# A two-layer graph network on one core: the order of the linear layer and the scores inside a slot

## The chip, the cores and the metric

The kernel runs on one core of a Trainium2 chip. The metric is the device time of one execution in microseconds; lower is better. A core has a matrix engine (TensorE, PE in the profile), a vector engine (VectorE, DVE), an activation engine (ScalarE, ACT), a general engine (GpSimd, POOL) and a queue that issues transfers (SyncE, SP). Each runs its own list of instructions in order, and they signal each other with semaphores.

## The reference, cut to what matters

There are 32 batch elements of 256 rows with 384 features. Two layers follow each other, and a residual with a last normalisation ends it.

```python
B, S, H, L = 32, 256, 384, 2
for l in range(L):
    u_left  = einsum('bih,bjh->bij', h, h @ W_left[l].T)  / sqrt(H)
    u_right = einsum('bih,bjh->bij', h, h @ W_right[l].T) / sqrt(H)
    u = u_left * triu(adj) + u_right * swapaxes(triu(adj, k=1), 1, 2)
    e = exp(u) * adj
    attention = e / (sum(e, axis=2) + 1e-10)
    h_lin = h @ W_lin[l].T + b_lin[l]
    ctx = attention @ h_lin
    h = relu(layer_norm(ctx) * ln_a[l] + ln_b[l])
return layer_norm(x + h)
```

## The kernel before, in words

The work is cut into 64 slots. A slot is one layer of one batch element. Four elements (a quad, `STREAMS = 4`) go through layer 0 one after the other and then through layer 1, so a quad has eight phases, and there are eight quads. Slot n is phase n mod 8 of quad n // 8. Phases 0 to 3 are layer 0, phases 4 to 7 are layer 1. Each engine has its list of what to do in a slot written out by hand; there is no planner. An engine works in one slot on leftovers of earlier slots too: the attention of slot n ends in slot n + 1, and the residual and last normalisation of a layer-1 slot n are spread over the slots n + 1 to n + 3.

All products are in fp32 precision out of three passes: each operand is kept as a rounded part (`hi`) and the rest (`lo`), and a product is hi·hi + lo·hi + hi·lo. So every product has nine matmuls for the three blocks of 128 features (`NH = 3`, `PASSES`). ScalarE writes the `hi` part and VectorE subtracts it to get the `lo` part.

TensorE does in a slot: `project` for the three blocks c of features (18 matmuls each, line 452), which makes `g`, the left and right products of the weights with `h`; then `context` of the slot before (12 matmuls, line 506, 384 or 386 columns); then the linear layer and the scores (54 matmuls). `g` is copied out of PSUM in two steps for each c: `take_g` on ScalarE (line 618, the `hi` part) and `split_g` on VectorE (line 829, the `lo` part, counted by the semaphore `g_lo_ready`).

The linear layer and the scores are done for the two blocks of 128 rows, i and j. `linear(s, i)` makes columns 0 to 255 of the linear layer (line 465). `scores(s, j)` first makes, in one group of nine matmuls of 2 x 128 columns (line 480), the linear layer's last third (columns 256 to 383) together with the scores against the rows' own block, and then the other 256 columns of scores (line 486). After line 480 `hl_done` is raised, which lets `add_bias` on VectorE (line 835) take the block's linear layer; after line 486 `score_done` is raised, which lets `mask_scores` (lines 844 and 848) take the scores. `mask_scores` feeds `exponent` on ScalarE, `weigh` and `split_p` on VectorE, and those the `context` of the next slot. The `hi` part of the linear layer is made on ScalarE (line 623) and its `lo` part on GpSimd (`split_hl`, line 1065).

`linear(s, i)` waits for the first i + 1 blocks of `g_lo_ready`; `scores` waits for all three. In the first matmul of `linear(s, 0)` two columns more are made than needed (`FURTHER_LIN = 2`, 258 columns); they are overwritten by line 480.

The order on VectorE decides when the third block's `lo` part is there. It stands behind these in `slot` (lines 970 to 983):

```python
mask_scores(prev, 1); weigh(prev)
if s.layer == 0: transpose_adj(s)
transpose_h(nxt)
split_g(s, 0); split_g(s, 1)
if outputs(before):
    measure(before); out_variance(before)
split_g(s, 2)
```

`outputs(before)` is true where the slot two back is of layer 1: in phases 6, 7, 0 and 1. Phases 0 and 1 are of layer 0 as well and transpose the adjacency matrix, so they hold all of these. `measure` waits for GpSimd's `add_residual`.

Of the kernel before, what the change touches and what calls it, by code (L numbers as in the profile page):

```python
# [10 lines left out]
P = 128  # L11
# [6 lines left out]
PASSES = (("hi", "hi"), ("lo", "hi"), ("hi", "lo"))  # L18
# [48 lines left out]
def build(nc, x, adj, w_left, w_right, w_lin, b_lin, ln_a, ln_b, out):  # L67
    B, S, H = x.shape
    L = w_left.shape[0]
    NS, NH = S // P, H // P  # L70
# [7 lines left out]
    TILE = 32  # L78
    QUARTERS = P // TILE
    LINE = 64  # L80
    FURTHER_LIN = 2
    ROW = L * H + 2 * S
    DDOF = (H / (H - 1.0)) ** 0.5

    with ExitStack() as ctx:
# [3 lines left out]
        def bank(name, shape):  # L89
            return ctx.enter_context(nc.psum_tensor(name, shape, F32))  # L90

        def sem(name):
            return ctx.enter_context(nc.semaphore(name))
# [3 lines left out]
        def placed(name, starts, *dims):  # L97


            def one(part, start):  # L100
                size = dims[0][0] * dims[0][1]
                view = sb(f"{name}_{part}", [P, -(-(start + size) // LINE) * LINE], F32R)[:, start:start + size]
                for d, (count, _) in enumerate(dims):
                    kept = "p " + " ".join(f"d{e}" for e in range(d))
                    view = view.rearrange(f"{kept} (n r) -> {kept} n r", n=count)
                    used = dims[d + 1][0] * dims[d + 1][1] if d + 1 < len(dims) else 1
                    view = view[(slice(None),) * (d + 2) + (slice(0, used) if used > 1 else 0,)]
                return view

            return {part: one(part, start) for part, start in zip(("hi", "lo"), starts)}  # L110
# [3 lines left out]
        ht = placed("ht", (0, 0), (HALVES, NH * S), (NH, S), (S, 1))  # L114
# [4 lines left out]
        wt = {part: rows[:, :, 0:L * H].rearrange("p k (l h) -> p l k h", l=L) for part, rows in wt_g_rows.items()}  # L119
# [48 lines left out]
        proj = [both[:, c, 0:2 * S] for c in range(NS)] + [bank("proj2", [P, 2 * S])]  # L168
# [25 lines left out]
        wt_lo_ready = sem("wt_lo_ready")  # L194
# [12 lines left out]
        g_lo_ready = sem("g_lo_ready")  # L207
        hl_done = sem("hl_done")
# [80 lines left out]
        def is_first(s):  # L289
            return s.first_quad and s.phase == 0  # L290
# [5 lines left out]
        def is_last(s):  # L296
            return s.fixed and s.quad == LAST.quad and s.phase == LAST.phase
# [120 lines left out]
        def _(pe):  # L418
            def transpose_lin():
                pe.wait_ge(w_loaded[0][2], 16)  # L420
                for k in range(NH):
                    for o in range(NH):
                        last = nc.tensor.transpose(lin_bank[k][:, o * P:(o + 1) * P],
                                                   w_stage[:, 2, o, k * P:(k + 1) * P], ident[:, :])
                    last.then_inc(wt_done, 1)

            def project(s, c):

                if c < NS:
                    pe.wait_ge(hl_full_ready, s.done(NS, c + 1 - NS))  # L430
                    pe.wait_ge(masked_ready, s.done(NS, c + 1 - NS))
                if c == 0 and not is_first(s):
                    pe.wait_ge(ht_hi_ready, s.done(NH, NH))
                    pe.wait_ge(ht_lo_ready, s.done(NH, NH))
                for w, side in ((wr, 0), (wl, 1)):
                    if c == 0 and s.first_quad and s.phase == STREAMS:
                        pe.wait_ge(w_hi_ready, (2 + side + 1) * NH - 1)
                        pe.wait_ge(w_lo_ready, (2 + side + 1) * NH)
                    if is_first(s) and c == 0 and side == 0:
                        pe.wait_ge(first_w_ready, 1)  # L440
                    elif is_first(s):
                        pe.wait_ge(w_hi_ready, 2 * c + side)
                    at = side * S
                    steps = [(k, a, b) for k in range(NH) for a, b in PASSES]
                    if is_first(s) and c == 0:
                        steps = [(k, a, b) for a, b in PASSES for k in range(NH)]
                    for step, (k, a, b) in enumerate(steps):
                        if is_first(s) and c == 0 and side == 0 and a == "hi":
                            pe.wait_ge(ht_hi_ready if b == "hi" else ht_lo_ready, k + 1)
                        if is_first(s) and a == "lo":  # L450
                            pe.wait_ge(w_lo_ready, 2 * c + side + 1)
                        last = nc.tensor.matmul(proj[c][:, at:at + S], w[a][:, s.layer, k, c, :], ht[b][:, s.half, k, :],  # L452
                                                start=(step == 0), stop=(step == len(steps) - 1))
                last.then_inc(g_done, 1)

            def linear(s, i):


                pe.wait_ge(g_lo_ready, s.done(NH, i + 1))
                if i == 0 and s.first_quad and s.stream == 0:  # L460
                    pe.wait_ge(wt_lo_ready, NH * (s.layer + 1))
                for k in range(NH):
                    for a, b in PASSES:
                        wide = S + FURTHER_LIN if i == 0 and k == 0 and a == b else S
                        nc.tensor.matmul(proj[i][:, 0:wide], ht[a][:, s.half, k, i * P:(i + 1) * P],  # L465
                                         wt[b][:, s.layer, k, 0:wide],
                                         start=(k == 0 and a == b), stop=(k == NH - 1 and b == "lo"))

            def third_columns(s, part, k, j):

                at = k * ROW + s.layer * H + S
                step = k * ROW + L * H + j * P - at
                return wt_g[part][:, at:at + 2 * step].rearrange("p (n r) -> p n r", n=2)[:, :, 0:P]

            def scores(s, j):

                pe.wait_ge(g_lo_ready, s.done(NH, NH))
                for k in range(NH):
                    for a, b in PASSES:
                        last = nc.tensor.matmul(proj[j][:, S:2 * S].rearrange("p (n r) -> p n r", n=2),  # L480
                                                ht[a][:, s.half, k, j * P:(j + 1) * P], third_columns(s, b, k, j),
                                                start=(k == 0 and a == b), stop=(k == NH - 1 and b == "lo"))
                last.then_inc(hl_done, 1)
                for k in range(NH):
                    for a, b in PASSES:
                        last = nc.tensor.matmul(score[j], ht[a][:, s.half, k, j * P:(j + 1) * P],  # L486
                                                g[b][:, k, (j + 1) * P:(j + 3) * P],
                                                start=(k == 0 and a == b), stop=(k == NH - 1 and b == "lo"))
                last.then_inc(score_done, 1)
# [8 lines left out]
            def context(s):  # L498
                context_bank_free(s)
                for i in range(NS):  # L500
                    for j in range(NS):
                        if i == 0:
                            pe.wait_ge(p_lo_ready, s.done(NS, j + 1))
                        for a, b in PASSES:
                            wide = HL if b == "hi" else H
                            last = nc.tensor.matmul(ctx_ps[:, i, 0:wide], pt[a][:, j, i * P:(i + 1) * P],  # L506
                                                    hl[b][:, j, 0:wide],
                                                    start=(j == 0 and a == b), stop=(j == NS - 1 and b == "lo"))
                    last.then_inc(ctx_done, 1)
# [6 lines left out]
            def slot(s):  # L516
                prev = s.shift(-1)
                project(s, 0)
                project(s, 1)
                if is_first(s):  # L520
                    transpose_lin()
                project(s, 2)
                if not is_first(s):
                    context(prev)
                linear(s, 0)
                if is_last(s):
                    scores(s, 0)
                    linear(s, 1)
                else:
                    linear(s, 1)  # L530
                    scores(s, 0)
                scores(s, 1)

            def first():
                pe.wait_ge(consts_ready, 1)
# [10 lines left out]
            def last():  # L546
# [4 lines left out]
                for j in range(NS):  # L551
# [11 lines left out]
                    for i in range(NS):  # L563
                        last = context_pass(LAST, i, j, "lo", "hi")
                        if j == NS - 1:
                            last.then_inc(ctx_done, 1)

            run_slots(slot, pe, first, last)

        @block.scalar  # L570
# [587 lines left out]
```

## Time and profile before

| | us |
|---|---|
| median of three runs | 944.24 (944.01 to 945.18) |
| the profiled execution, whole | 943.74 |
| its span, first to last instruction | 942.0 |
| TensorE busy | 927.5 (98%) in 7711 matmuls |
| VectorE busy | 776.2 (82%) |
| ScalarE busy | 554.5 (59%) |
| GpSimd busy | 407.2 (43%) |

The table is the head of the profile page. The profiled execution takes 1.74 us more than its span, the launch and the end. A matmul's duration in the rows overlaps with the next one's, so what a matmul costs is read from start to start.

### The profile page before, as it was taken

The numbers are of one execution on the slowest core, as the hardware profiler recorded it, in microseconds if no ns is written. First come the engines' busy times: TensorE is split into PE (matmuls) and PEld (weight loads), VectorE is DVE, ScalarE is ACT, GpSimd is POOL, SyncE is SP. The second block draws the span as 40 slices with busy tenths as digits, with TensorE's granted clock in tenths as the row PEclk, the third lists the DMA queues.
The fourth block names the chain that finished last, engine by engine and source line by source line (L and its number), as shares of the span: only waits on it lengthen the run. The fifth ranks groups of instructions, "written<-read, shape, count | busy, mean of one in ns | idle before, by whom it ended". The sixth has DMA issues, their size and how long they took to land.

```text
span 942.0 us, 21235 instructions
## 1 busy us (share of the span) xinstructions
PE 927.5 (98%) x7711; PEld 925.5 (98%) x7711; DVE 776.2 (82%) x1754; ACT 554.5 (59%) x1216; POOL 407.2 (43%) x422
## 2 busy tenths in 40 slices
PE   9999999999999999999999999999999999999994
PEld 8999999999999999999999999999999999999994
DVE  6887988778987799878897789877898778987787
ACT  4565656656656656566556555565665665565565
POOL 2332564335642356324563236532465325553252
PEclk9999999999999999999999999999999999999997
DMA  9854244333452343514345252542416343263201
GB/s 172 183 130 83 57 104 110 85 74 79 85 141 52 73 91 75 152 41 85 78 87 144 53 84 63 131 100 67 95 37 148 83 83 81 48 149 86 51 2 67
DMA packets 310280, 85.01 MB, mean 90 GB/s; under 512 B 272928, under 2 KB 310176, under 8 KB 310176
## 3 DMA queue, kind: packets, MB, share of 16 engines
q1 hardware_dynamic: 309216, 82.81, 39.5%
q8 instruction: 61, 1.00, 0.5%
q10 hardware_dynamic: 960, 0.85, 0.4%
q14 instruction: 43, 0.35, 0.1%
HBM read 58.46 MB, written 25.17 MB: 89 GB/s over the span
## 4 chain that ended last, share of the span: by engine, by line
PE 98%; DVE 1%; issue 1%; DMA 0%; ACT 0%; POOL 0%; SPq 0%; POOLq 0%; DVEq 0%; ACTq 0%
PE both L452 28%; PE ctx_ps L506 14%; PE proj L452 14%; PE both L465 14%; PE both L486 14%; PE both L480 14%; DMA x_res<-in_x 0%; PE ctx_ps L513 0%; DVE masked L844 0%; POOL out_inv L1060 0%; DVE stats L873 0%; DVE hl_lo L867 0%; DVE masked L848 0%; SPq L358 0%; DVE expd L852 0%
## 5 line engine op out<-in xcount | busy, mean ns | idle before, releaser
L1056 POOL TENSOR_TENSOR std<-moments,half 128x2 f32<-128x2 f32 x64 | 82.7, 1292 | 230.6 <-DVE moments L878 230.6
L1065 POOL TENSOR_TENSOR hl_lo<-hl_full,hl_hi 128x384 fp32r<-128x384 f32 x126 | 130.9, 1051 | 93.7 <-ACT hl_hi L623 93.7
L452 PE MATMUL both<-ht_hi,wr_hi 128*128 128x256 f32 x384 | 107.1, 279 | 0.6 <-issue 0.6
L628 ACT ACTIVATE expd<-masked 128x256 f32<-128x256 f32 x128 | 53.6, 419 | 91.8 <-DVE masked L848 91.7
L465 PE MATMUL both<-wt_g_hi,ht_lo 128*128 128x256 f32 x384 | 106.4, 277 | 0.0
L465 PE MATMUL both<-wt_g_hi,ht_hi 128*128 128x256 f32 (+1 forms) x384 | 106.3, 277 | 0.0
L465 PE MATMUL both<-wt_g_lo,ht_hi 128*128 128x256 f32 x384 | 106.2, 277 | 0.0
L486 PE MATMUL both<-wt_g_lo,ht_hi 128*128 128x256 f32 x384 | 106.1, 276 | 0.0
L452 PE MATMUL both<-ht_hi,wr_lo 128*128 128x256 f32 x384 | 106.1, 277 | 0.0
L452 PE MATMUL both<-ht_lo,wr_hi 128*128 128x256 f32 x384 | 106.0, 277 | 0.0
L452 PE MATMUL both<-ht_lo,wl_hi 128*128 128x256 f32 x384 | 106.0, 277 | 0.0
L452 PE MATMUL both<-ht_hi,wl_hi 128*128 128x256 f32 x384 | 106.0, 277 | 0.0
L452 PE MATMUL both<-ht_hi,wl_lo 128*128 128x256 f32 x384 | 106.0, 277 | 0.0
L480 PE MATMUL both<-wt_g_hi,ht_hi 128*128 128x256 f32 x384 | 106.0, 276 | 0.0
L480 PE MATMUL both<-wt_g_hi,ht_lo 128*128 128x256 f32 x384 | 106.0, 276 | 0.0
L480 PE MATMUL both<-wt_g_lo,ht_hi 128*128 128x256 f32 x384 | 106.0, 276 | 0.0
L486 PE MATMUL both<-wt_g_hi,ht_hi 128*128 128x256 f32 x384 | 106.0, 276 | 0.0
L486 PE MATMUL both<-wt_g_hi,ht_lo 128*128 128x256 f32 x384 | 106.0, 276 | 0.0
L844 DVE TENSOR_TENSOR masked<-both,mask 128x384 f32<-128x384 f32 x128 | 71.0, 554 | 32.1 <-PE both L486 31.8
L652 ACT ACTIVATE zy<-zy,inv_std 128x384 f32<-128x384 f32 x62 | 34.9, 610 | 91.9 <-DVE zy L884 91.1
L1084 POOL TENSOR_TENSOR zy<-zy,c_row 128x384 f32<-128x384 f32 x62 | 63.5, 1047 | 56.0 <-ACT zy L652 56.0
L618 ACT CAST wt_g_hi<-both 128x512 fp32r<-128x512 f32 x128 | 71.3, 581 | 27.9 <-PE both L452 27.9
(132 smaller groups left out, 3370.9 us busy)
## 6 DMA issues: line engine op xcount, KB each, us to landing
z_rows<-zy SPq DMA_DIRECT2D x32, 384.0 KB, 2.5
tiles<-z_rows SPq DMA_DIRECT2D x128, 96.0 KB, 3.0
tiles<-in_x SPq DMA_DIRECT2D x124, 96.0 KB, 3.3
x_res<-in_x SPq DMA_DIRECT2D x31, 384.0 KB, 4.0
out<-zy SPq DMA_DIRECT2D x31, 384.0 KB, 3.1
adj_tiles<-in_adj SPq DMA_DIRECT2D x128, 64.0 KB, 2.6
adj_stage<-in_adj SPq DMA_DIRECT2D x31, 256.0 KB, 3.1
w_stage<-in_L_gnn_W_left SPq DMA_DIRECT2D x3, 192.0 KB, 4.3
```

Source lines behind the costliest of these rows:

```text
L452: last = nc.tensor.matmul(proj[c][:, at:at + S], w[a][:, s.layer, k, c, :], ht[b][:, s.half, k, :], start=(step == 0), stop=(step == len(s ...
L465: nc.tensor.matmul(proj[i][:, 0:wide], ht[a][:, s.half, k, i * P:(i + 1) * P], wt[b][:, s.layer, k, 0:wide], start=(k == 0 and a == b), st ...
L480: last = nc.tensor.matmul(proj[j][:, S:2 * S].rearrange("p (n r) -> p n r", n=2), ht[a][:, s.half, k, j * P:(j + 1) * P], third_columns(s, ...
L486: last = nc.tensor.matmul(score[j], ht[a][:, s.half, k, j * P:(j + 1) * P], g[b][:, k, (j + 1) * P:(j + 3) * P], start=(k == 0 and a == b) ...
L506: last = nc.tensor.matmul(ctx_ps[:, i, 0:wide], pt[a][:, j, i * P:(i + 1) * P], hl[b][:, j, 0:wide], start=(j == 0 and a == b), stop=(j == ...
L618: nc.scalar.copy(g["hi"][:, c, :], proj[c][:, :]).then_inc(g_hi_ready, 1)
L628: nc.scalar.activation(expd[:, j, :], masked[:, j, j * P:j * P + S], ACT.Exp, scale=1.0 / TEMPER).then_inc(exp_ready, 1)
L652: nc.scalar.activation(yi, yi, ACT.Identity, scale=inv_std[:, i:i + 1]).then_inc(scaled_ready, 1)
L844: nc.vector.tensor_tensor(masked[:, j, :], score_row[j], mask[:, s.stream, j, :], ALU.mult).then_inc(masked_ready, 1)
L1056: nc.gpsimd.tensor_tensor(std[:, :], moments[:, :, 1], half[:, :], ALU.pow).then_inc(std_ready, 1)
L1065: nc.gpsimd.tensor_tensor(hl["lo"][:, i, 0:H], hl_full[:, i, :], hl["hi"][:, i, 0:H].bitcast(F32), ALU.subtract).then_inc(hl_lo_ready, 1)
L1084: nc.gpsimd.tensor_tensor(yi, yi, c_row[:, :], ALU.add).then_inc(affine_ready, 1)
```

## The change

Only TensorE's list changes. The nine matmuls of line 480 are taken out of `scores` into a function `shared`, which waits for all three blocks of `g_lo_ready` (and in the first slot of each layer for the linear weights' `lo` part). For each block of rows the order becomes `shared`, `linear`, `scores`, in all slots alike. `hl_done` is raised at the end of `linear`. The wait in `linear` and the two further columns are gone.

```diff
-    FURTHER_LIN = 2
...
             def linear(s, i):
-                pe.wait_ge(g_lo_ready, s.done(NH, i + 1))
-                if i == 0 and s.first_quad and s.stream == 0:
-                    pe.wait_ge(wt_lo_ready, NH * (s.layer + 1))
                 for k in range(NH):
                     for a, b in PASSES:
-                        wide = S + FURTHER_LIN if i == 0 and k == 0 and a == b else S
-                        nc.tensor.matmul(proj[i][:, 0:wide], ht[a][:, s.half, k, i * P:(i + 1) * P],
-                                         wt[b][:, s.layer, k, 0:wide],
-                                         start=(k == 0 and a == b), stop=(k == NH - 1 and b == "lo"))
+                        last = nc.tensor.matmul(proj[i][:, 0:S], ht[a][:, s.half, k, i * P:(i + 1) * P],
+                                                wt[b][:, s.layer, k, 0:S],
+                                                start=(k == 0 and a == b), stop=(k == NH - 1 and b == "lo"))
+                last.then_inc(hl_done, 1)
...
+            def shared(s, j):
+                pe.wait_ge(g_lo_ready, s.done(NH, NH))
+                if j == 0 and s.first_quad and s.stream == 0:
+                    pe.wait_ge(wt_lo_ready, NH * (s.layer + 1))
+                for k in range(NH):
+                    for a, b in PASSES:
+                        nc.tensor.matmul(proj[j][:, S:2 * S].rearrange("p (n r) -> p n r", n=2),
+                                         ht[a][:, s.half, k, j * P:(j + 1) * P], third_columns(s, b, k, j),
+                                         start=(k == 0 and a == b), stop=(k == NH - 1 and b == "lo"))
...
             def scores(s, j):
-                pe.wait_ge(g_lo_ready, s.done(NH, NH))
-                for k in range(NH):
-                    for a, b in PASSES:
-                        last = nc.tensor.matmul(proj[j][:, S:2 * S].rearrange("p (n r) -> p n r", n=2),
-                                                ht[a][:, s.half, k, j * P:(j + 1) * P], third_columns(s, b, k, j),
-                                                start=(k == 0 and a == b), stop=(k == NH - 1 and b == "lo"))
-                last.then_inc(hl_done, 1)
...
-                linear(s, 0)
-                if is_last(s):
-                    scores(s, 0)
-                    linear(s, 1)
-                else:
-                    linear(s, 1)
-                    scores(s, 0)
-                scores(s, 1)
+                for i in range(NS):
+                    shared(s, i)
+                    linear(s, i)
+                    scores(s, i)
```

## Rows read from the trace of the kernel before

**Rows 1.** The page's chain that ended last, shares by engine

```profile
PE 98%; DVE 1%; issue 1%; DMA 0%; ACT 0%; POOL 0%; SPq 0%; POOLq 0%; DVEq 0%; ACTq 0%
```

**Rows 2.** Who TensorE waited for: us in total, times, longest

```profile
PE both L452 <- issue: 0.6, 2, 0.3
```

**Rows 3.** Timeline of TensorE, slot 10, from the linear layer's first matmul: start us, us

```profile
160.15 0.28 PE L465 MATMUL both<-wt_g_hi,ht_hi 128*128 128x258 f32 x1
...
160.73 0.28 PE L465 MATMUL both<-wt_g_lo,ht_hi 128*128 128x256 f32 x1
...
166.17 0.28 PE L486 MATMUL both<-wt_g_lo,ht_hi 128*128 128x256 f32 x1
```

**Rows 4.** Timeline of VectorE in slots 10 and 6, and slot 6's first linear matmul

```profile
158.88 0.69 DVE L829 TENSOR_TENSOR wt_g_lo<-proj,wt_g_hi 128x512 fp32r<-128x512 f32 x1 [0.74 <-ACT wt_g_hi L618]
...
101.80 0.68 DVE L829 TENSOR_TENSOR wt_g_lo<-proj,wt_g_hi 128x512 fp32r<-128x512 f32 x1
102.76 0.28 PE L465 MATMUL both<-wt_g_hi,ht_hi 128*128 128x258 f32 x1
```

**Rows 5.** Timeline of slot 0, third split_g and first linear matmul

```profile
16.39 0.69 DVE L829 TENSOR_TENSOR wt_g_lo<-proj,wt_g_hi 128x512 fp32r<-128x512 f32 x1 [0.76 <-ACT wt_g_hi L618]
15.57 0.28 PE L465 MATMUL both<-wt_g_hi,ht_hi 128*128 128x258 f32 x1
```

**Rows 6.** Timeline of phase 0, slots 8 and 56 (first and last of seven)

```profile
131.00 0.69 DVE L829 TENSOR_TENSOR wt_g_lo<-proj,wt_g_hi 128x512 fp32r<-128x512 f32 x1
131.45 0.28 PE L465 MATMUL both<-wt_g_hi,ht_hi 128*128 128x258 f32 x1
...
819.64 0.68 DVE L829 TENSOR_TENSOR wt_g_lo<-proj,wt_g_hi 128x512 fp32r<-128x512 f32 x1
```

**Rows 7.** Timeline of phase 1, slots 9, 25, 49 and 57 of seven

```profile
145.76 0.68 DVE L829 TENSOR_TENSOR wt_g_lo<-proj,wt_g_hi 128x512 fp32r<-128x512 f32 x1
145.80 0.28 PE L465 MATMUL both<-wt_g_hi,ht_hi 128*128 128x258 f32 x1
...
375.50 0.68 DVE L829 TENSOR_TENSOR wt_g_lo<-proj,wt_g_hi 128x512 fp32r<-128x512 f32 x1
...
719.91 0.68 DVE L829 TENSOR_TENSOR wt_g_lo<-proj,wt_g_hi 128x512 fp32r<-128x512 f32 x1
...
834.40 0.68 DVE L829 TENSOR_TENSOR wt_g_lo<-proj,wt_g_hi 128x512 fp32r<-128x512 f32 x1
834.44 0.28 PE L465 MATMUL both<-wt_g_hi,ht_hi 128*128 128x258 f32 x1
```

**Rows 8.** Timeline of VectorE and TensorE around a real wait, slot 3's start

```profile
50.74 0.55 DVE L844 TENSOR_TENSOR masked<-both,mask 128x384 f32<-128x384 f32 x1
...
51.39 0.36 PE L452 MATMUL both<-ht_hi,wr_hi 128*128 128x256 f32 x1 [0.23 <-issue]
51.59 0.28 PE L452 MATMUL both<-ht_hi,wr_lo 128*128 128x256 f32 x1
...
52.65 0.28 PE L452 MATMUL both<-ht_hi,wl_lo 128*128 128x256 f32 x1
```

**Rows 9.** Timeline of VectorE and GpSimd, end of slot 8; last row: slot 3

```profile
137.79 0.56 DVE L844 TENSOR_TENSOR masked<-both,mask 128x384 f32<-128x384 f32 x1
138.38 0.95 DVE L848 TENSOR_TENSOR masked<-masked 128x128 f32<-128x128 f32 x1
...
138.18 2.03 POOL L1065 TENSOR_TENSOR hl_lo<-hl_full,hl_hi 128x384 fp32r<-128x384 f32 x2
...
51.33 0.29 DVE L848 TENSOR_TENSOR masked<-masked 128x128 f32<-128x128 f32 x1
```

**Rows 10.** Timeline of VectorE ahead of block 0's add_bias, slot 8

```profile
135.82 0.15 DVE L931 SCALAR_TENSOR_TENSOR out_shift<-out_moments,out_inv 128x2 f32<-128x2 f32 x1
135.89 0.55 DVE L835 TENSOR_TENSOR hl_full<-both,b_row 128x384 f32<-128x384 f32 x1
```

**Rows 11.** Stretch near the end: us, busy (x) PE, PEld, DVE, ACT, POOL, clock, DMA, GB/s

```profile
920.00:930.00 10.00, 8.79 (x69) 8.35 (x69) 9.22 (x22) 6.16 (x16) 2.74 (x3) 1.00 0.06 23
```

More of the change, by code:

```diff
@@ L473, in third_columns, with scores @@
                 return wt_g[part][:, at:at + 2 * step].rearrange("p (n r) -> p n r", n=2)[:, :, 0:P]
-            def scores(s, j):
+            def shared(s, j):
                 pe.wait_ge(g_lo_ready, s.done(NH, NH))
+                if j == 0 and s.first_quad and s.stream == 0:
+                    pe.wait_ge(wt_lo_ready, NH * (s.layer + 1))
                 for k in range(NH):
                     for a, b in PASSES:
-                        last = nc.tensor.matmul(proj[j][:, S:2 * S].rearrange("p (n r) -> p n r", n=2),
-                                                ht[a][:, s.half, k, j * P:(j + 1) * P], third_columns(s, b, k, j),
-                                                start=(k == 0 and a == b), stop=(k == NH - 1 and b == "lo"))
-                last.then_inc(hl_done, 1)
+                        nc.tensor.matmul(proj[j][:, S:2 * S].rearrange("p (n r) -> p n r", n=2),
+                                         ht[a][:, s.half, k, j * P:(j + 1) * P], third_columns(s, b, k, j),
+                                         start=(k == 0 and a == b), stop=(k == NH - 1 and b == "lo"))
+            def scores(s, j):
                 for k in range(NH):
```

## Prediction, made before the changed kernel ran

> **What bounds the kernel now.** I read the chain that ended last first: 98% of it is TensorE [rows 1]. Then the waits of TensorE: its lines in the slots wait 0.6 us in all, twice, in the first slots [rows 2]. The reader is to see that no engine but TensorE sets the end, and that any new wait of TensorE is paid in full. Then the timeline of TensorE from the linear layer on: 160.73 to 166.17 us holds 48 intervals of matmuls with 256 columns, 5.44 us, so 0.1133 us each, without a gap [rows 3]. Over 48 slots the linear layer's first matmul comes at a fixed distance, (834.44 - 145.80) / 48 = 14.347 us [rows 7]. So the second question is the only one that is left: when is the third block of `g_lo` ready, for which the first matmul after `context` has to wait in the changed kernel? For that I read the timeline of VectorE at line 829 in every slot.
>
> **The change part by part.**
>
> *The number of matmuls* stays 54 in this part of a slot, with the same columns but for the two further ones. Those are 64 x 2 columns at 0.1133 / 256 us, 0.06 us less. Nothing is moved on VectorE, ScalarE, GpSimd or SP, and no transfer. All orders there stay, so what changes for them is only when TensorE raises a semaphore.
>
> *The order inside the slot.* `hl_done` of block 0 is raised after 18 matmuls instead of 27 and `score_done` of block 0 after 27 instead of 36, 9 x 0.1133 = 1.02 us earlier; block 1 keeps its places (45 and 54). In the last slot nothing but the order of nine and nine changes. I count the earlier semaphores as nothing. In slot 8 `add_bias` of block 0 starts at 135.89, when VectorE's step before it ends (135.97, with the overlap that rows of one engine have): it waits for VectorE's own list and not for TensorE [rows 10]. So work in the phases that matter does not move forward.
>
> *The wait moves forward.* Before, the first 18 matmuls after `context` needed only the first two blocks of `g_lo`, so the third had 18 x 0.1133 = 2.04 us more. In the changed kernel it is needed at once. Behind the waiting instruction stand all 54 matmuls of the slot and the next slot's `project`; and behind these `add_bias`, `mask_scores` and the whole attention. The third `split_g` ends like this against the linear layer's first matmul:
>
> - Slot 0 has no `context` to cover it: 16.39 + 0.69 = 17.08 against 15.57, 1.51 us late [rows 5].
> - In phases 2 to 7 it is early: 0.58 us in slot 10 [rows 3, 4], 0.28 us in slot 6, where VectorE has `measure` in front of it [rows 4]. (Slot 23, two ahead of slot 25, comes out level; its wait is part of slot 25's by what follows.)
> - In phase 0 of quads 1 to 7 it is late: 131.00 + 0.69 - 131.45 = 0.24 us in slot 8, and 819.64 + 0.68 against 131.45 + 48 x 14.347 = 820.10, 0.22 us in slot 56; 1.85 us in the seven together [rows 6].
> - In phase 1 of the same quads it is later still: 0.64 us in slot 9, 0.83 in slot 25 (375.50 + 0.68 - 145.80 - 16 x 14.347), 0.93 in slot 49, 0.64 in slot 57 [rows 7]; the other three are like slots 9 and 57, 0.65 each. Together 4.99 us.
>
> *What a wait costs beyond the lateness.* The nearest real one is at 51.39: VectorE ended at 50.74 + 0.55 = 51.29, the matmul started 0.10 us later, and the second followed after 0.20 us instead of 0.113, since its weights were not loaded ahead [rows 8]. That is 0.10 + 0.09 = 0.19; I take 0.18. So a slot stalls only where `split_g` ends less than 0.18 us ahead; slot 6 with 0.28 is clear by 0.10.
>
> *Do the waits of phases 0 and 1 add?* This is the choice that matters most. When TensorE is 0.42 us late after slot 8, its `score_done` for block 1 is 0.42 us late, and VectorE's chain of slot 9 starts with that one. If the chain simply follows, both waits count. But in slot 8 the second addition of `mask_scores` takes 0.95 us instead of 0.29 and ends at 139.33, where the first of GpSimd's two `split_hl` ends (138.18 + half of 2.03 = 139.20) [rows 9]. Its start at 138.38 has room for 0.66 us before its own length matters. GpSimd's time hangs on work ahead of the wait, so it stays, and the chain of slot 9 stays with it. Then TensorE's 0.42 us of slot 8 are taken off what it waits in slot 9, and a quad pays the lateness of phase 1 only, once with 0.18. I take this: 4.99 + 7 x 0.18 = 6.25 us. If both add it is 1.85 + 7 x 0.18 = 3.11 us more.
>
> The Trainium skill, "SBUF — State Buffer", section "Who interferes with whom", says that a VectorE instruction with two SBUF inputs shares a read interface with a GpSimd instruction that reads SBUF, and that whichever issues first holds it for its whole length. The 0.95 us beside GpSimd's row agrees [rows 9]. By this rule the sum is 7.9 us, without it 11.0.
>
> *Slot 0* pays 1.51 + 0.18 = 1.69 us. Nothing takes it off later: the two waits of rows 2, one of them that of rows 8, are ends of chains that start with `context`'s results and so come as much later. I keep them.
>
> *The step from `context` to the next matmuls* without the two further columns stands in no row. Now the first five intervals take 160.73 - 160.15 = 0.58 us against 5 x 0.1133, 0.01 too much [rows 3]. After the real wait the nine intervals from 51.59 to 52.65 take 1.06 against 1.02, 0.04 too much [rows 8]. So the price lies between -0.01 and +0.04 us in each of the 49 slots that do not stall: -0.5 to +2.0 us. I take nothing, since the near row is the step itself and differs in two columns alone.
>
> *Sum.* 6.25 + 1.69 - 0.06 = 7.9 us on the profiled execution's 943.74: 951.6 us. The median of the runs is 0.5 above the profiled one, so 952.1 for a median: slower by 0.8%.
>
> **The rivals.**
>
> 1. *The waits of phases 0 and 1 add* (the chain of slot 9 follows TensorE): 952.1 + 3.1 = 955.2. For it speaks that `mask_scores` of block 1 starts with TensorE's semaphore; against it the 0.95 us [rows 9].
> 2. *Not slower: VectorE comes as much earlier.* Block 0's linear layer and scores are there 1.02 us sooner. If that brought the third `split_g` of the next slot forward, it would decide from 0.93 + 0.18 us on in all fourteen slots, and 944 less 0.06 would be left but for slot 0: 945.8, no measurable change. Against it: VectorE doesn't wait for TensorE there [rows 10], and slot 0 has no slot before it.
> 3. *The step after `context` is worse without the columns*: 2 us more, 954.1, by the upper bound above. If the slower beat (1.06 / 9 = 0.118) lasted through all 54 matmuls, 64 x 54 x 0.0045 = 15 us more, 967. Against that: it ends by itself after some ten matmuls in rows 8.
> 4. *The clock falls* in slot 0's new idle stretch of 1.4 us. From 920 to 930 us TensorE is idle for 1.2 us in all and its granted clock is 1.00 [rows 11], so I doubt it; at half the clock the 54 matmuls behind would take 6.1 us more, 958.2 at most.
> 5. *Phases 6 and 7 stall too*, since 0.10 us of clearance is thin: 16 slots of up to 0.1 us, 953.7.
>
> **How the numbers follow.** The forecast 67%, rival 1 13%, rival 2 5%, rival 3 9%, rival 4 2%, rival 5 4%. A difference under 0.2% (1.9 us) is about what a measurement of this kernel can't tell from none. The forecast itself has 951.6 (the bound -0.5) less about 0.4 for the two late slots 25 and 49, which may not recur, and less 0.7 if the restart price is half, as the low end: 950.3. The high end takes in rival 1 and the better part of rival 3: 955.6. Outside stay 5% below (rival 2) and some 5% above. Slower by over 0.2%: 0.94; within: 0.04, rival 2 without its slot 0 being hidden; faster: 0.02, if the step after `context` gains as well.
>
> **What would show it.** In the waits of TensorE a new row, lines 480 waiting for VectorE's `g_lo` (line 829), in about 16 slots; none in phases 2 to 5. Slot 0's first matmul of line 480 comes at about 17.2 us. In slot 9 line 480 starts about 0.74 us after where 145.80 would be, counted from slot 0's shift, and slot 8 to 10 lose about 0.82 us together and not 1.24. Slots without a wait keep 14.35 us. `add_bias` and `mask_scores` of block 0 come up to 1 us earlier in phases 2 to 4 with no effect on TensorE. The prediction is wrong if line 480 waits for something else, if the quads lose nearer to 1.3 us each, or if the beat of 0.1133 us changes.

## The result and the profile after

The changed kernel takes 961.17 us in the median of four runs (960.15 to 961.48), beside 944.12 us (943.64 to 945.18) for the kernel before in four runs: a ratio of 1.018 (95% interval 1.0168 to 1.0192). It is slower by 17 us. The forecast was 952.1 us with a range of 950.3 to 955.6; the sign was right, the time lies 5.6 us above the range.

The profiled execution of the changed kernel took 960.15 us. These are the head of its page, its chain that ended last, and two groups of instructions (busy us, mean ns of one, idle before). Lines 451, 459, 477, 485, 505 and 824 are now `project`, `linear`, `shared`, `scores`, `context` and `split_g`.

```profile
span 958.4 us, 21235 instructions
...
PE 941.8 (98%) x7711; PEld 936.1 (98%) x7711; DVE 762.4 (80%) x1754; ACT 553.1 (58%) x1216; POOL 404.3 (42%) x422
...
PE 93%; DVE 4%; DMA 1%; issue 1%; ACT 0%; SPq 0%; POOL 0%; POOLq 0%; ACTq 0%; DVEq 0%
...
L485 PE MATMUL both<-wt_g_lo,ht_hi 128*128 128x256 f32 x384 | 108.0, 281 | 0.0
...
L451 PE MATMUL both<-ht_hi,wl_hi 128*128 128x256 f32 x384 | 105.9, 277 | 0.0
```

The chain is the counterpart of [rows 1]: VectorE has taken 4%. Where line 477 waits, the chain now goes back over VectorE's list to line 824, as forecast; the share counts the work ahead of the wait too and is not the size of the waits. The busy time of TensorE is the second thing to see, and the larger one: with the same 7711 matmuls it is 941.8 us, where the table before has 927.5. A matmul in `scores` has a mean of 281 ns, one in `project` 277. A wait would show as idle time; here the work itself has become longer.

TensorE's waits (the counterpart of [rows 2]: us in total, times, longest), from the views of its matmuls and of its weight loads:

```profile
PE both L477 <- DVE wt_g_lo L824: 1.6, 2, 1.4
PEld both L477 <- DVE wt_g_lo L824: 5.5, 15, 1.6
```

Fifteen waits, of the kind and about the number forecast (16). They hold 5.5 us at most, while the span has grown by 16.4. The timeline of VectorE and TensorE in slots 0, 8 and 9 shows three of them, against [rows 5, 6, 7]:

```profile
15.19 0.69 DVE L824 TENSOR_TENSOR wt_g_lo<-proj,wt_g_hi 128x512 fp32r<-128x512 f32 x1 [0.75 <-ACT wt_g_hi L613]
15.94 0.38 PE L477 MATMUL both<-wt_g_hi,ht_hi 128*128 128x256 f32 x1 [1.40 <-DVE wt_g_lo L824]
...
132.35 0.69 DVE L824 TENSOR_TENSOR wt_g_lo<-proj,wt_g_hi 128x512 fp32r<-128x512 f32 x1
...
133.09 0.38 PE L477 MATMUL both<-wt_g_hi,ht_hi 128*128 128x256 f32 x1
...
147.09 0.68 DVE L824 TENSOR_TENSOR wt_g_lo<-proj,wt_g_hi 128x512 fp32r<-128x512 f32 x1
147.37 0.34 PE L505 MATMUL ctx_ps<-hl_lo,pt_hi 128*128 128x384 f32 x1
147.83 0.38 PE L477 MATMUL both<-wt_g_hi,ht_hi 128*128 128x256 f32 x1
```

In each of the three the first matmul of line 477 starts 0.05 to 0.06 us after the third `split_g` ends. In slot 9 the step from `context` takes 147.83 - 147.37 = 0.46 us, where one without a wait takes 0.18.

Where the rest went is seen in slot 10, which waits for nothing. From the timeline of TensorE (start us, duration us), to be read against [rows 3]:

```profile
154.07 0.28 PE L451 MATMUL both<-ht_hi,wr_hi 128*128 128x256 f32 x1
...
162.28 0.28 PE L477 MATMUL both<-wt_g_hi,ht_hi 128*128 128x256 f32 x1
...
162.87 0.28 PE L477 MATMUL both<-wt_g_lo,ht_hi 128*128 128x256 f32 x1
...
168.52 0.28 PE L485 MATMUL both<-wt_g_lo,ht_hi 128*128 128x256 f32 x1
168.64 0.28 PE L451 MATMUL both<-ht_hi,wr_hi 128*128 128x256 f32 x1
```

From the sixth matmul after `context` to the last of the slot it is 48 intervals in both kernels. Before they take 5.44 us, 0.1133 each [rows 3]; now 168.52 - 162.87 = 5.65, 0.1177 each. From `project` to `project` the slot takes 168.64 - 154.07 = 14.57 us instead of 14.347. Between slots that follow each other without a wait the distance is 14.593 us, 0.246 more than before.

I call 0.1133 us for 256 columns the fast beat and 0.1177 the slow beat. Counted over the starts of all matmuls, all 64 slots hold the fast beat in the kernel before. In the changed kernel 55 hold the slow one from the step after `context` to the end of the slot, and nine the fast one (slots 0, 8, 9, 16, 17, 24, 33, 41 and 49). All nine begin with a wait. Six more slots begin with a wait and come out slow. No slot without a wait is fast. In these two kernels `project` of the next slot always goes back to the fast beat, within some six matmuls. The granted clock was 0.996 over the run, so the clock is not the cause.

The account of the 16.4 us between the two spans: 55 slots x 0.246 = 13.5 (0.22 in the 54 matmuls, 0.025 in the first matmuls of the next `project`). The fifteen waits hold 1.57 in slot 0 and 1.72 in the other fourteen beyond a normal step, and 15 x 0.105 = 1.6 for the second interval after each: 4.9. Off go 0.5 at two waits of `project` in slots 2 and 3, which shrink beside the slow beat, 1.2 at the start (the third `split_g` of slot 0 ends at 15.19 + 0.69 = 15.88, before at 17.08 [rows 5], though nothing ahead of it was changed; this start differs from run to run), and 0.2 at the end. That is 16.5.

### The profile page after: what moved, and what is told of

Read it like the earlier page. It is cut to its first block, busy times and chain, and to the rows that moved or that the text cites. A ratio compares the mean times of both kernels' runs of the same rounds, so it can differ in the third digit from the quotient of the medians.

```text
span 958.4 us, 21235 instructions
## 1 busy us (share of the span) xinstructions
PE 941.8 (98%) x7711; PEld 936.1 (98%) x7711; DVE 762.4 (80%) x1754; ACT 553.1 (58%) x1216; POOL 404.3 (42%) x422
## 4 chain that ended last, share of the span: by engine, by line
PE 93%; DVE 4%; DMA 1%; issue 1%; ACT 0%; SPq 0%; POOL 0%; POOLq 0%; ACTq 0%; DVEq 0%
PE both L451 25%; PE both L477 14%; PE both L485 14%; PE both L459 14%; PE ctx_ps L505 13%; PE proj L451 13%; DVE wt_g_lo L824 1%; DMA w_stage<-in_L_gnn_W_lin 1%; DVE expd L847 1%; DVE out_stats L900 0%; DVE h_t L792 0%; DVE masked L839 0%; DVE pt_lo L851 0%; DVE masked L843 0%; ACT pt_hi L628 0%
## 5 line engine op out<-in xcount | busy, mean ns | idle before, releaser
L1060 POOL TENSOR_TENSOR hl_lo<-hl_full,hl_hi 128x384 fp32r<-128x384 f32 x126 | 128.1, 1027 | 104.3 <-ACT hl_hi L618 104.3
L477 PE MATMUL both<-wt_g_hi,ht_hi 128*128 128x256 f32 x384 | 109.3, 285 | 2.0 <-DVE wt_g_lo L824 1.6
L485 PE MATMUL both<-wt_g_lo,ht_hi 128*128 128x256 f32 x384 | 108.0, 281 | 0.0
L477 PE MATMUL both<-wt_g_hi,ht_lo 128*128 128x256 f32 x384 | 107.9, 281 | 0.0
L477 PE MATMUL both<-wt_g_lo,ht_hi 128*128 128x256 f32 x384 | 107.9, 281 | 0.0
L485 PE MATMUL both<-wt_g_hi,ht_lo 128*128 128x256 f32 x384 | 107.8, 281 | 0.0
L459 PE MATMUL both<-wt_g_lo,ht_hi 128*128 128x256 f32 x384 | 107.8, 281 | 0.0
L459 PE MATMUL both<-wt_g_hi,ht_hi 128*128 128x256 f32 x384 | 107.8, 281 | 0.0
L459 PE MATMUL both<-wt_g_hi,ht_lo 128*128 128x256 f32 x384 | 107.8, 281 | 0.0
L485 PE MATMUL both<-wt_g_hi,ht_hi 128*128 128x256 f32 x384 | 107.8, 281 | 0.0
L830 DVE TENSOR_TENSOR hl_full<-both,b_row 128x384 f32<-128x384 f32 x128 | 70.9, 554 | 29.8 <-PE both L459 28.9
```

Of the source, the lines that this page charges most:

```text
L459: last = nc.tensor.matmul(proj[i][:, 0:S], ht[a][:, s.half, k, i * P:(i + 1) * P], wt[b][:, s.layer, k, 0:S], start=(k == 0 and a == b), s ...
L830: nc.vector.tensor_tensor(hl_full[:, i, :], proj[i][:, 0:H], b_row[:, s.layer, :], ALU.add).then_inc(hl_full_ready, 1)
L1060: nc.gpsimd.tensor_tensor(hl["lo"][:, i, 0:H], hl_full[:, i, :], hl["hi"][:, i, 0:H].bitcast(F32), ALU.subtract).then_inc(hl_lo_ready, 1)
```

## The experiments

The theory: the two further columns in the first matmul after `context` decide which beat the 54 matmuls behind it keep; without them it is the slow one, whatever their order. The rivals: the new order or the new operand of the first matmuls (line 477 reads two separate blocks of columns) is slow; or the waits cost far more than their lateness. Times are medians; each ratio is to the kernel before, timed beside it on the same chip (944.0 to 944.5 us).

**The columns alone, and the waits alone.** The first kernel is the one before without the two columns, the second is the one before with both columns and the early wait.

```diff
-    FURTHER_LIN = 2
+    FURTHER_LIN = 0
```

> The kernel before with FURTHER_LIN at 0: the first matmul after the context has 256 columns instead of 258, order and waits as before. Theory A (the two further columns decide at which beat, 0.1133 or 0.1178 us a matmul, the 54 matmuls after the context run): all 64 slots go to the slow beat, 14.59 us a slot instead of 14.35, so about 944.1 + 63 x 0.246 = 959.6 us. Theory B (the split form of line 480 coming first decides): no change, 944. Theory C (the wait for the third block right after the context, which lets the instructions queued ahead run out, decides): no change, 944.

```diff
             def linear(s, i):
-                pe.wait_ge(g_lo_ready, s.done(NH, i + 1))
+                pe.wait_ge(g_lo_ready, s.done(NH, NH))
```

> The kernel before with its order and its two further columns, but the first linear block already waits for all three blocks of g_lo. Theories A and B: the beat stays at 0.1133 in slots that do not wait, and only the waits are paid: by the working of the prediction 1.7 us in slot 0 and 6.2 in phases 0 and 1 together, 952 us; 955 if the waits of phases 0 and 1 add. Theory C: the slow beat in the other 49 slots as well, about 952 + 49 x 0.24 = 964 us.

Without the columns: 958.62 us, 1.0151 (1.0136 to 1.0166). All 64 slots hold the slow beat and none waits for `g_lo`. Slot 10 in its timeline:

```profile
162.48 0.28 PE L465 MATMUL both<-wt_g_hi,ht_hi 128*128 128x256 f32 x1
...
163.06 0.28 PE L465 MATMUL both<-wt_g_lo,ht_hi 128*128 128x256 f32 x1
...
168.72 0.28 PE L486 MATMUL both<-wt_g_lo,ht_hi 128*128 128x256 f32 x1
```

48 intervals in 5.66 us, with the old order, the old operands and no wait. So the removal of two columns makes the slow beat by itself, and neither the order nor line 477's operand is needed for it.

With the wait alone: 951.72 us, 1.0077 (1.006 to 1.0094), which is the forecast's own 952.1 within 0.4. Some of that closeness is luck: between the two profiled spans it is 8.1 us, made up of 7.7 of waits, 1.0 of four slow slots, which the forecast did not have, less 0.6 for an earlier third `split_g` in slot 0. Sixty slots are fast; four (0, 33, 41 and 49), all of them behind a wait, are slow. Weight loads' waits first, then slots 8 and 9:

```profile
PEld both L465 <- DVE wt_g_lo L829: 8.4, 16, 1.6
```

```profile
132.34 0.68 DVE L829 TENSOR_TENSOR wt_g_lo<-proj,wt_g_hi 128x512 fp32r<-128x512 f32 x1
133.07 0.39 PE L465 MATMUL both<-wt_g_hi,ht_hi 128*128 128x258 f32 x1
...
139.52 0.56 DVE L844 TENSOR_TENSOR masked<-both,mask 128x384 f32<-128x384 f32 x1 [0.38 <-PE both L486]
140.11 0.56 DVE L848 TENSOR_TENSOR masked<-masked 128x128 f32<-128x128 f32 x1
...
139.51 2.04 POOL L1065 TENSOR_TENSOR hl_lo<-hl_full,hl_hi 128x384 fp32r<-128x384 f32 x2
...
147.09 0.68 DVE L829 TENSOR_TENSOR wt_g_lo<-proj,wt_g_hi 128x512 fp32r<-128x512 f32 x1
147.83 0.39 PE L465 MATMUL both<-wt_g_hi,ht_hi 128*128 128x258 f32 x1
```

From the first matmul of slot 8 to that of slot 9 it is 147.83 - 133.07 = 14.76 us, 0.41 more than 14.347: slot 8's second interval, 0.11 longer, and slot 9's step from `context`, 0.30 longer. With slot 8's own step (0.28) and slot 9's second interval (0.11) the two waits cost 0.80 us a quad, where the forecast had 0.82 and rival 1 1.24. The reason given is also to be seen: line 848 starts 0.60 us after line 1065 instead of 0.20 [rows 9] and takes 0.56 us instead of 0.95, so 0.4 us of TensorE's lateness end in it. By the Trainium skill, "SBUF — State Buffer", section "Who interferes with whom", a VectorE instruction with two SBUF inputs is blocked by a GpSimd instruction that reads SBUF and was issued before it. The trace agrees: the first half of line 1065's 2.04 us ends at 140.53, and line 848 at 140.67, 0.14 us later; before the change it is 0.13 [rows 9].

**The columns put elsewhere.** The changed kernel, with two columns more in the first matmul of `scores(s, 0)`, the nineteenth after `context`, written to two free columns of the bank.

```diff
+                        wide = S + 2 if j == 0 and k == 0 and a == b else S
-                        last = nc.tensor.matmul(score[j], ht[a][:, s.half, k, j * P:(j + 1) * P],
-                                                g[b][:, k, (j + 1) * P:(j + 3) * P],
+                        last = nc.tensor.matmul(both[:, j, 2 * S:2 * S + wide], ht[a][:, s.half, k, j * P:(j + 1) * P],
+                                                g[b][:, k, (j + 1) * P:(j + 1) * P + wide],
```

> The changed kernel with two further columns in the first matmul of the second score group of block 0 (258 columns, the 19th of the 54; the two columns are written to a free place of the bank). If a matmul of 258 columns brings the fast beat wherever it stands, the first 18 matmuls of a slow slot stay at 0.1178 and the other 36 go to 0.1133, which gives back 36 x 0.0044 = 0.16 us and some 0.02 at the next project in about 55 slots: 951 us. If the beat is decided only at the step from the context to the next matmuls, no change against the changed kernel, 961 us.

955.52 us, 1.0116 (1.0101 to 1.0131), between the two times expected. Slot 10, which does not wait, and slot 16, which does:

```profile
163.45 0.28 PE L477 MATMUL both<-wt_g_lo,ht_hi 128*128 128x256 f32 x1
...
164.86 0.28 PE L459 MATMUL both<-wt_g_lo,ht_hi 128*128 128x256 f32 x1
...
164.98 0.28 PE L486 MATMUL both<-wt_g_hi,ht_hi 128*128 128x258 f32 x1
...
165.56 0.28 PE L486 MATMUL both<-wt_g_lo,ht_hi 128*128 128x256 f32 x1
...
168.96 0.28 PE L486 MATMUL both<-wt_g_lo,ht_hi 128*128 128x256 f32 x1
...
250.34 0.28 PE L477 MATMUL both<-wt_g_lo,ht_hi 128*128 128x256 f32 x1
...
251.70 0.28 PE L459 MATMUL both<-wt_g_lo,ht_hi 128*128 128x256 f32 x1
...
251.81 0.28 PE L486 MATMUL both<-wt_g_hi,ht_hi 128*128 128x258 f32 x1
...
252.40 0.28 PE L486 MATMUL both<-wt_g_lo,ht_hi 128*128 128x256 f32 x1
...
255.93 0.28 PE L486 MATMUL both<-wt_g_lo,ht_hi 128*128 128x256 f32 x1
```

Slot 10 takes 1.41 / 12 = 0.1175 ahead of the 258 columns and 3.40 / 30 = 0.1133 behind them. Slot 16 is the other way about: 1.36 / 12 = 0.1133 ahead and 3.53 / 30 = 0.1177 behind. In all 49 slots that come to this place slow the beat turns fast, and in all 15 that come fast (each behind a wait) it turns slow. So two columns do not set the fast beat: here they turn one beat into the other. A longer matmul in the middle of a steady row of equal ones is enough for it; `context` need not be near.

**Another switch into the stretch.** The changed kernel, with `context`'s third pass as wide as the other two, 386 instead of 384 columns (the two columns of the `lo` part are set to zero once, so the sums stay).

```diff
-                            wide = HL if b == "hi" else H
+                            wide = HL
```

> The changed kernel with the context's third pass at 386 columns as its other two (the two columns of the lo part are zeros), so that the last matmul ahead of the step is two columns longer and the first one after it keeps 256. If only the first matmul after the step decides, the slow beat stays: 961 us. If what counts is how the columns on both sides of the step add up, the beat can change to the fast one: about 961 - 55 x 0.27 = 946 to 949 us with the waits staying.

952.56 us, 1.0087 (1.0072 to 1.0102). 58 slots are fast and six slow, a slot without a wait takes 14.367 us, and the new order, line 477 first, is untouched. Slot 10 again has 5.44 us for its 48 intervals:

```profile
162.62 0.28 PE L477 MATMUL both<-wt_g_lo,ht_hi 128*128 128x256 f32 x1
...
168.06 0.28 PE L485 MATMUL both<-wt_g_lo,ht_hi 128*128 128x256 f32 x1
```

So the beat that the 54 matmuls keep depends on the lengths of matmuls ahead of them too, and what is left of the change with the beat repaired is about the forecast again. Two columns more in the first matmul of line 477 itself were not tried. The 946 to 949 us expected were missed: they took the waits as they are in the changed kernel (5.5 us in 15), and the longer `context` costs 0.02 us a slot. Beside the fast beat the waits are 7.4 us in 17:

```profile
PEld both L477 <- DVE wt_g_lo L824: 7.4, 17, 1.6
```

**Both causes taken away.** The kernel just shown, with its 386 columns, and with `shared` waiting block by block, so that its first six matmuls need no third block of `g_lo`.

```diff
             def shared(s, j):
-                pe.wait_ge(g_lo_ready, s.done(NH, NH))
                 for k in range(NH):
+                    pe.wait_ge(g_lo_ready, s.done(NH, k + 1))
                     for a, b in PASSES:
```

> The changed kernel's order, with the context at 386 columns in all passes as in e4 and the wait on g_lo spread over the group of line 480: each third of its nine matmuls waits for its own block, so the third block is needed 6 matmuls (0.68 us) later. If the slow beat and the wait are the two causes and there is no third, both are mostly gone: slot 0 waits 1.0 us instead of 1.7, phase 0 not at all, phase 1 up to 0.2 us, the longer context costs 0.02 us a slot: 947 to 949 us, the upper end if some of the waits leave the slow beat behind. If something else of the new order costs time, it stays near e4's 952.6.

947.77 us, 1.0038 (1.0025 to 1.005). 60 slots are fast from the second third of their 54 matmuls on, and four slow (33, 41, 49 and 57, all of phase 1, which wait for a moment between the first nine). The waits have gone to 1.3 us in three:

```profile
PEld both L477 <- DVE wt_g_lo L824: 1.3, 3, 0.9
```

Beat and waits together are 961.17 - 947.77 = 13.4 of the 17 us. In the 3.75 us that are left (4.2 between the profiled spans) are the four slow slots (4 x 0.2), 63 x 0.02 = 1.3 for the longer `context`, the 1.3 of waits and some 0.1 of a restart in each slot of phase 1. It does not beat the kernel before.

**What sets the beat: the number of columns.** Four columns in every slot of the kernel before, and then 0, 2, 4, ... 14 columns by the phase of the slot.

```diff
-    FURTHER_LIN = 2
+    FURTHER_LIN = 4
```

> The kernel before with four further columns instead of two. If each two columns turn the beat over, four turn it twice and the slow beat is there: about 958.6 us as e1. If any first matmul longer than 256 columns sets the fast beat: 944 us.

```diff
-                        wide = S + FURTHER_LIN if i == 0 and k == 0 and a == b else S
+                        wide = S + 2 * s.phase if i == 0 and k == 0 and a == b else S
```

> The kernel before with a number of further columns that goes with the phase of the slot: 0, 2, 4, 6, 8, 10, 12, 14 in phases 0 to 7, each eight times. So far 0 and 4 gave the slow beat after a context and 2 the fast one. If the beat turns with each two columns: phases 1, 3, 5, 7 fast, half of the slots slow, 944 + 32 x 0.247 = 952 us. If 2 columns are a single place: only phase 1 fast, 944 + 55 x 0.247 = 957.6 us. Which phases are fast stands in the profile either way.

Four: 959.59 us, 1.0161 (1.0146 to 1.0176), 63 slots slow; only slot 0, which has no `context` ahead, is fast. By phase: 947.96 us, 1.0042 (1.0022 to 1.0061), below both times expected. Slots 10 and 11, with four and with six columns:

```profile
160.63 0.28 PE L465 MATMUL both<-wt_g_hi,ht_hi 128*128 128x260 f32 x1
...
161.22 0.28 PE L465 MATMUL both<-wt_g_lo,ht_hi 128*128 128x256 f32 x1
...
166.87 0.28 PE L486 MATMUL both<-wt_g_lo,ht_hi 128*128 128x256 f32 x1
...
175.24 0.28 PE L465 MATMUL both<-wt_g_hi,ht_hi 128*128 128x262 f32 x1
...
175.82 0.28 PE L465 MATMUL both<-wt_g_lo,ht_hi 128*128 128x256 f32 x1
...
181.26 0.28 PE L486 MATMUL both<-wt_g_lo,ht_hi 128*128 128x256 f32 x1
```

5.65 us against 5.44 for the same 48 intervals. 0 and 4 columns give the slow beat, 2, 6, 8, 10, 12 and 14 the fast one, in all eight quads alike. Sixteen slow slots at 0.246 are 3.9 us, and 3.8 were measured. So it is no threshold. Behind `context` and without a wait the outcome is the same for the same lengths, and the runs give no rule for it. Two multiples of four, 8 and 12, are on the fast side, so it is not that either. Each width from 6 on was run in one phase alone, so that width and phase are not told apart there.

**What sets the beat: where operands lie, and `context`.** Three kernels without the two columns: `wt_g`, the moving operand of the 54 matmuls, shifted by 32 elements within a line of 64, their stationary operand `ht` with both parts shifted by 16, and `ht` with only its `lo` part shifted by 32. And the kernel before, with two columns more in `context`'s first matmul (written to columns that nothing reads).

```diff
-        wt_g = ...[:, 3 * LINE // 4:3 * LINE // 4 + NH * ROW + S]
+        wt_g = ...[:, LINE // 4:LINE // 4 + NH * ROW + S]
```

> The kernel before without the two columns (as e1), and the tensor that holds W_lin and g (the moving operand of the 54 matmuls) starts 32 elements earlier, at 16 instead of 48 in its line of 64. If the slow beat is a matter of how the moving operand lies against the stationary one, this place gives another beat: 944 us if the fast one comes by itself, something other than e1's 958.6 in any case. If the place doesn't matter: 958.6 us.

```diff
-        ht = placed("ht", (0, 0), (HALVES, NH * S), (NH, S), (S, 1))
+        ht = placed("ht", (LINE // 4, LINE // 4), (HALVES, NH * S), (NH, S), (S, 1))
```

> The kernel before without the two columns (as e1), and both parts of the tensor ht start 16 elements into their line of 64 instead of 0. ht is the stationary operand of the linear layer and the scores and the moving one of project. If the slow beat comes from where the stationary operand lies, the 54 matmuls go to the fast beat without any column: 944 us, if project stays as it is. If not, 958.6 us as e1.

```diff
-        ht = placed("ht", (0, 0), (HALVES, NH * S), (NH, S), (S, 1))
+        ht = placed("ht", (0, LINE // 2), (HALVES, NH * S), (NH, S), (S, 1))
```

> As e10, but only the lo part of ht is moved, by 32 elements. If the place of the stationary operand is the cause and it is enough that the two parts lie differently: 944 us; if the place has nothing to do with it: 958.6 us; between the two if the beat changes in one of three passes.

```diff
-                            wide = HL if b == "hi" else H
+                            wide = HL + 2 * (i == 0 and j == 0 and a == b) if b == "hi" else H
```

> The kernel before with two columns more (388) in the first matmul of each slot's context, the linear layer's two kept. The context's matmuls take 520 ns for three with 386, 386 and 384 columns, where the fast beat's 0.1133 us plus 130 columns at 2.4 GHz would be 0.1675 us each. If the context runs on the slow beat and two columns turn it over, up to 12 x 6 ns = 0.07 us a slot come back, 4 us: 940 us; and the linear layer behind it may turn to the slow beat, 0.25 us a slot: 956. If the context's columns, which are no multiple of 64, turn the beat at each matmul anyway: 944 us.

The place of `wt_g` changes next to nothing: 958.1 us, 1.0142 (1.0127 to 1.0157), slow in 63 slots; slot 0, slow without the shift, comes out fast. The place of `ht` does change the beat, to none of the times expected. With both parts shifted it is 979.75 us (two runs), 1.0377 (1.0347 to 1.0407), and with the `lo` part alone 962.05 us (two runs), 1.0189 (1.016 to 1.0219). Slot 10 of the first, then of the second:

```profile
166.05 0.28 PE L465 MATMUL both<-wt_g_lo,ht_hi 128*128 128x256 f32 x1
...
171.74 0.28 PE L486 MATMUL both<-wt_g_lo,ht_hi 128*128 128x256 f32 x1
```

```profile
154.79 0.28 PE L452 MATMUL both<-ht_hi,wr_hi 128*128 128x256 f32 x1
...
161.14 0.34 PE L506 MATMUL ctx_ps<-hl_hi,pt_hi 128*128 128x386 f32 x1
...
163.85 0.28 PE L465 MATMUL both<-wt_g_lo,ht_hi 128*128 128x256 f32 x1
...
169.31 0.28 PE L486 MATMUL both<-wt_g_lo,ht_hi 128*128 128x256 f32 x1
```

In the first the 48 intervals take 5.69 us, and `project` too is slow (0.119 us an interval). In the second the 54 matmuls are near the fast beat without any further column, 5.46 us; instead `project`, in which `ht` is the moving operand (the rows name it first), takes 6.35 us from its first matmul to `context`, where the kernel before takes 158.06 - 151.94 = 6.12. So the beat hangs on where the parts of `ht` lie. These two kernels show that, and not by what rule. The shift also makes the buffer of each shifted part one line of 64 elements longer, so tensors laid out behind it can lie further on by whole lines; no run separates that.

The longer `context` matmul gives 944.96 us, 1.0007 (0.9997 to 1.0016): no measurable change. In slot 10 `context`'s intervals are 0.1754 us on average instead of 0.1734, and the 54 matmuls stay fast.

## Why the prediction was wrong

**The step that failed is "the step from `context` to the next matmuls".** It was sized at -0.5 to +2.0 us and taken as nothing, "since the near row is the step itself and differs in two columns alone". By the first experiment the two columns are all that matters: 14.1 us, by the account above 13.5 in the changed kernel. The working took the price of a transition, -0.01 to +0.04 us, from two places at which the beat came back to 0.1133 after it. It did not allow for a transition whose end is another steady beat. The second clause of rival 3 named just that, "If the slower beat (1.06 / 9 = 0.118) lasted through all 54 matmuls", 15 us and 967 us in all; it was dismissed because the slow beat ended by itself in `project` [rows 8]. `project` has other operands and recovers in the kernels before and after; the 54 matmuls do not.

**The waits were right, and are there as forecast when the beat is left alone:** 7.9 us forecast, 7.7 in the trace with the early wait alone. A restart was put at 0.18 us and takes 0.16, 0.05 to 0.06 until the matmul starts and 0.105 in the second interval. That the waits of phases 0 and 1 do not add, the choice called the most important, held (0.80 us a quad). Rival 1 is out.

**In the changed kernel the same waits are smaller,** 4.9 us instead of 7.9. TensorE needs 0.246 us more in each slow slot, so VectorE comes earlier against it: phase 0 waits 0.05 us beyond a normal step and phase 1 0.05 to 0.34, where with the early wait alone it is 0.28 to 0.30 and 0.28 to 0.59. Slots 33, 41 and 57, behind a slow slot of phase 0, wait 0.05; slots 9, 17 and 25, behind a fast one, 0.28 to 0.30. Two causes of a loss that were priced one by one do not sum: 951.72 - 944.49 = 7.23 for the early wait and 958.62 - 944.49 = 14.13 for the columns would be 21.36, and 17.05 were measured.

**Slot 0** waits 1.57 + 0.1 us against the 1.69 forecast: right. That nothing takes it off later holds too: with the early wait alone slots 1 to 3 take 44.16 us, and 44.14 before. In the changed kernel waits of `project` in slots 2 and 3 shrink by 0.5 us, and they shrink without the columns too, where slot 0 does not wait: there a part of the slow beat's time goes into them.

**The earlier semaphores** bring nothing, as forecast: in the new order with 386 columns slots 32 and 33, both fast, lose 0.79 us, against 0.80 in the old order with the early wait. Rival 2 is out. Rival 4 is out too, the granted clock is 0.996 over the run and 1.00 from 14 to 20 us, around slot 0's wait. Rival 5 is out: with the wait alone one slot of phases 6 and 7 waits, slot 23, for 0.05 us, and with 386 columns slots 23 and 31 do, the longer for 0.12. The slots without a wait were to keep 14.35 us. They take 14.593, which is the sign named last: "if the beat of 0.1133 us changes".

## What to carry to other kernels

A row of equal matmuls can keep one of two steady beats, 4% apart, for as long as it lasted here, and two columns more or less, a wait ahead of it or an operand's place can turn it over. So where an edit takes out or moves a matmul of an odd width, or the first one after a change of shape, price it over the whole row behind it and not over the one step, and read the beat from start to start in the profile after. With a queue that is 98% TensorE, 0.0045 us an interval is worth more than a dozen waits.

## What the runs showed of the hardware that I had not expected

- The two beats: 0.1133 and 0.1177 us for a matmul of 128 x 128 by 256 columns at a granted clock of 0.995 to 1.00, each stable over all 48 intervals that were measured, and 0.1185 with both parts of `ht` shifted.
- The beat is turned over by two columns more in one matmul, either way (49 slots to fast, 15 to slow). At the start of the row, behind `context` and without a wait, 0 and 4 columns more go with the slow beat and 2 and 6 to 14 with the fast one, in all quads alike; slot 0, with no `context` ahead, is fast with 4.
- After a real wait it can come out on either side: 9 fast and 6 slow of the 15 in the changed kernel, with waits of like length on both sides.
- The place of the operand `ht` decides the beat, 958.62 to 979.75 us for a shift of 16 elements in both parts, most of it in `project`; the place of `wt_g` does next to nothing (958.1). Two columns more in `context`'s first matmul leave the fast beat as it is (944.96), two more in each matmul of its third pass turn the slow one (961.17 to 952.56).
- Open: what the two beats are in the engine. The runs show what turns them over and not why; the lengths ahead, the place of `ht` and a wait all do it. The weight loads of the 54 matmuls show a part of it: from the seventh to the 36th each takes 0.187 to 0.188 us in fast slots; in the slow slots of the changed kernel those of the hi·hi pass take 0.192, and with four columns those of `ht`'s `lo` part. With `wt_g` shifted none is longer and the beat is slow all the same, so a longer load goes with the slow beat and does not make it.
